# Complex attention scores: from two 64-row contractions to one over 128 rows

**Profile.** One profiled execution on the slowest core, in us unless ns is written; L12 is line 12 of the kernel. 1 busy time (PEld: TensorE's weight loads), 2 busy tenths in 40 slices (PEclk: granted clock), 3 DMA queues, 4 the chain that ended last, 5 costly groups with the idle time before them and its releaser, 6 DMA issues. The chain is left out here.

```text
span 3415.9 us, 42998 instructions
## 1 busy us (share of the span) xinstructions
PE 3223.0 (94%) x16784; PEld 2703.7 (79%) x16784; DVE 1389.0 (41%) x2270; ACT 970.6 (28%) x1558; POOL 208.1 (6%) x275
## 2 busy tenths in 40 slices
PE   9999999998999999997999999997999999668986
PEld 7888888887888888887999999997778887445565
DVE  3222222224411251135566656665121111498882
ACT  3111111114411351133333333332221121345432
POOL 4000000000111110120000000000000000000000
PEclk9999999999999999998999999998999999899998
DMA  5222222224633352354212221224323220211000
GB/s 167 75 77 77 76 75 77 77 92 134 175 96 98 107 174 75 98 154 148 98 72 75 98 98 57 91 98 147 149 103 125 111 80 25 111 70 56 31 31 7
DMA packets 121753, 323.11 MB, mean 95 GB/s; under 512 B 22464, under 2 KB 22480, under 8 KB 116048
## 3 DMA queue, kind: packets, MB, share of 16 engines
q1 hardware_dynamic: 96816, 240.23, 20.4%
q0 software_dynamic: 24864, 81.89, 8.1%
HBM read 219.31 MB, written 102.76 MB: 94 GB/s over the span
## 5 line engine op out<-in xcount | busy, mean ns | idle before, releaser
L41 PE MATMUL psum<-w_hi,x_hi 128*128 128x512 f32 x1152 | 449.2, 390 | 7.7 <-DVE w_lo L205 7.7
L42 PE MATMUL psum<-w_lo,x_hi 128*128 128x512 f32 x1152 | 449.1, 390 | 0.0
L43 PE MATMUL psum<-w_hi,x_lo 128*128 128x512 f32 x1152 | 448.9, 390 | 0.0
L41 PE MATMUL psum<-h_hi,w_hi 128*128 128x512 f32 x1024 | 400.7, 391 | 3.2 <-DVE s_lo L502 3.2
L42 PE MATMUL psum<-h_lo,w_hi 128*128 128x512 f32 x1024 | 399.3, 390 | 0.0
L43 PE MATMUL psum<-h_hi,w_lo 128*128 128x512 f32 x1024 | 399.3, 390 | 0.0
L205 DVE TENSOR_TENSOR w_lo<-w_raw,w_hi 128x512 fp32r<-128x512 f32 x144 | 99.0, 693 | 559.5 <-ACT w_hi L171 559.3
L475 DVE TENSOR_TENSOR w_lo<-w_raw,w_hi 128x512 fp32r<-128x512 f32 x176 | 121.6, 692 | 441.6 <-ACT w_hi L417 440.9
L171 ACT ACTIVATE w_hi<-w_raw 128x512 fp32r<-128x512 f32 x144 | 90.8, 631 | 602.9 <-PE psum L43 602.9
L41 PEld LDWEIGHTS psum<-w_hi,x_hi 128*128 128x128 f32 x1152 | 216.9, 188 | 52.8 <-DVE x_lo L220 7.7
L42 PEld LDWEIGHTS psum<-w_lo,x_hi 128*128 128x128 f32 x1152 | 216.9, 188 | 45.0
(11 more groups left out here) (238 smaller groups left out, 6112.5 us busy)
## 6 DMA issues: line engine op xcount, KB each, us to landing
w_raw<-in_w SPq DMA_DIRECT2D x320, 256.0 KB, 2.7
y_scratch<-y_rows POOLq DMA_DIRECT2D x64, 256.0 KB, 2.3
z<-y_scratch POOLq DMA_DIRECT2D x16, 1024.0 KB, 6.1
oT_scratch<-o_hi SPq DMA_DIRECT2D x16, 1024.0 KB, 4.0
oT_scratch<-o_lo SPq DMA_DIRECT2D x16, 1024.0 KB, 5.9
ri_in<-RI_scratch SPq DMA_DIRECT2D x8, 2048.0 KB, 7.9
sT_scratch<-s_hi POOLq DMA_DIRECT2D x60, 256.0 KB, 6.9
sT_scratch<-s_lo POOLq DMA_DIRECT2D x60, 256.0 KB, 8.2
```

Source lines behind the costliest of these rows:

```text
L41: pe.matmul(out, a_hi, b_hi, start=start, stop=False)
L42: pe.matmul(out, a_hi, b_lo, start=False, stop=False)
L43: return pe.matmul(out, a_lo, b_hi, start=False, stop=stop)
```

**Timings so far.**

| | us |
|---|---|
| time, median of 3 runs | 3420.15 |
| lowest and highest | 3417.87, 3421.19 |
| span of the profiled execution | 3415.9 |
| TensorE busy in it | 3223.0 (94%) |
| weight loads busy | 2703.7 (79%) |
| VectorE busy | 1389.0 (41%) |
| ScalarE busy | 970.6 (28%) |

**Task.**

```python
qr, qi = heads(sr @ Wq_r.T + bq_r), heads(si @ Wq_i.T + bq_i)
kr, ki = heads(sr @ Wk_r.T + bk_r), heads(si @ Wk_i.T + bk_i)
vr, vi = heads(sr @ Wv_r.T + bv_r), heads(si @ Wv_i.T + bv_i)
ar = einsum('bhnd,bhmd->bhnm', qr, kr) + einsum('bhnd,bhmd->bhnm', qi, ki)
ai = einsum('bhnd,bhmd->bhnm', qi, kr) - einsum('bhnd,bhmd->bhnm', qr, ki)
mag = sqrt(ar ** 2 + ai ** 2 + 1e-08) * HD ** (-0.5)
w = softmax(mag, axis=-1)
out_r, out_i = einsum('bhnm,bhmd->bhnd', w, vr), einsum('bhnm,bhmd->bhnd', w, vi)
attn_r = out_r @ Wo_r.T + bo_r
attn_i = out_i @ Wo_i.T + bo_i
```

**Change tried.** Queries and keys of a head now lie over all 128 lanes: the real part on 64 of them and the imaginary part on the other 64. A score needs one contraction; the second form of the keys (halves exchanged, one negated) is written by ScalarE from the first. Each eviction of a projection now writes two halves of 64 lanes. The weights of the imaginary projections have their halves exchanged on the host. The output tile groups its two kinds differently, so an eviction of the sums is one instruction instead of two, and the load of the outputs in the next stage becomes eight DMAs instead of two. The staging buffer for raw weights has two slots instead of four, in the attention and for the output weights of the next stage.

```diff
-def sum_pieces(psum, o, j):
+def sum_piece(psum, o, j):
     g, odd = j // 2, j % 2
-    for half in range(2):
-        lanes = slice(half * HD, (half + 1) * HD)
-        src = psum[lanes, j, :].rearrange("p (d n q) -> p d n q", n=N, q=32)
-        yield o[lanes, :, half ^ odd, :, g:BLK:2].rearrange("p n d q -> p d n q"), src
+    src = psum[:, j, :].rearrange("p (d n q) -> p d n q", n=N, q=32)
+    return o[:, odd, :, :, g:BLK:2].rearrange("p n d q -> p d n q"), src
+
+def head_halves(x, m, dt):
+    cross = m // 2
+    for side in range(2):
+        lanes = slice(side * HD, (side + 1) * HD)
+        yield lanes, x[lanes, 2 * dt + (side ^ cross)]
...
-        split = WeightSplit(chip, "c_w", [t["ri"][:, i, :, :].rearrange("p c f -> p (c f)") for i in range(4)], [
+        split = WeightSplit(chip, "c_w", [t["stage"][:, i, :] for i in range(2)], [
...
-        q_r = [sb(f"q_r_{part}", [P, DT, N, BLK], F32R) for part in ("hi", "lo")]
-        q_i = [sb(f"q_i_{part}", [P, DT, N, BLK], F32R) for part in ("hi", "lo")]
-        k3 = [sb(f"k3_{part}", [P, DT, 3, N, BLK], F32R) for part in ("hi", "lo")]
+        q = [sb(f"q_{part}", [P, H, N * BLK], F32R) for part in ("hi", "lo")]
+        k = [sb(f"k_{part}", [P, 2, H, N * BLK], F32R) for part in ("hi", "lo")]
...
-        o = [sb(f"o_{part}", [P, N, 2, DT, BLK], F32R) for part in ("hi", "lo")]
+        o = [sb(f"o_{part}", [P, 2, N, DT, BLK], F32R) for part in ("hi", "lo")]
...
             def scores(i):
-                pe.wait_ge(neg_done, 4 * (i + 1))
+                pe.wait_ge(turned_done, 8 * (i + 1))
...
-                    for d in range(2):
-                        dt = 2 * dtp + d
-                        for n, (q, first) in enumerate(((q_r, 1), (q_i, 0))):
-                            for x, y in ((0, 0), (0, 1), (1, 0)):
-                                for odd in range(2):
-                                    lanes = slice(odd * HD, (odd + 1) * HD)
-                                    ks = k3[y][lanes, dt, first:first + 2].rearrange("p c n q -> p c (n q)")[:, :, g::2]
-                                    mm = pe.matmul(bank[:, 2 * jj + odd, 256 * d:256 * d + 256],
-                                                   group(q[x][lanes, dt], g), ks,
-                                                   start=(n, x, y) == (0, 0, 0), stop=(n, x) == (1, 1))
-                                    if (d, n, x) == (1, 1, 1):
-                                        mm.then_inc(score_done, 1)
+                        for d in range(2):
+                            h = 2 * (2 * dtp + d) + odd
+                            qs = [q[x][:, h, g::2] for x in range(2)]
+                            ks = [k[x][:, :, h, g::2] for x in range(2)]
+                            mm = mm3(pe, bank[:, j, 256 * d:256 * d + 256], qs[0], qs[1], ks[0], ks[1], True, True)
+                        mm.then_inc(score_done, 1)
...
             def projections_hi(b):
...
-                    for d in range(2):
-                        dt = 2 * pair + d
-                        a = act.activation(dest(0, m, dt), bank[:, j, d * 256:(d + 1) * 256], ACT.Identity,
-                                           bias=bqk[:, m, dt:dt + 1])
+                    for side in range(2):
+                        for d in range(2):
+                            dt = 2 * pair + d
+                            lanes, dst = dest(0, m, dt)[side]
+                            a = act.activation(dst, bank[lanes, j, d * 256:(d + 1) * 256], ACT.Identity,
+                                               bias=bqk[lanes, m, dt:dt + 1])
                     a.then_inc(proj_hi, 1)
+
+            def turned_keys(b):
+                for x, done in ((0, proj_hi), (1, proj_lo)):
+                    for pair in range(2):
+                        act.wait_ge(done, 8 * b + 7 + pair)
+                        for side, sign in ((0, -1.0), (1, 1.0)):
+                            lanes, other = (slice(y * HD, (y + 1) * HD) for y in (side, 1 - side))
+                            act.activation(k[x][lanes, 1, 4 * pair:4 * pair + 4, :],
+                                           k[x][other, 0, 4 * pair:4 * pair + 4, :].bitcast(F32),
+                                           ACT.Copy, scale=sign).then_inc(turned_done, 1)
...
             projections_hi(0)
+            turned_keys(0)
             values_copy(0)
             with act.Fori(0, NBLK - 1) as i:
                 softmax(i)
                 projections_hi(i + 1)
+                turned_keys(i + 1)
                 sums_hi(i)
                 values_copy(i + 1)
...
             def projections_lo(b):
...
-                    for d in range(2):
-                        dt = 2 * pair + d
-                        a = dve.scalar_tensor_tensor(out=dest(1, m, dt), in0=bank[:, j, d * 256:(d + 1) * 256],
-                                                     scalar=bqk[:, m, dt:dt + 1], in1=dest(0, m, dt).bitcast(F32),
-                                                     op0=ALU.add, op1=ALU.subtract)
+                    for side in range(2):
+                        for d in range(2):
+                            dt = 2 * pair + d
+                            (lanes, hi), (_, lo) = dest(0, m, dt)[side], dest(1, m, dt)[side]
+                            a = dve.scalar_tensor_tensor(out=lo, in0=bank[lanes, j, d * 256:(d + 1) * 256],
+                                                         scalar=bqk[lanes, m, dt:dt + 1], in1=hi.bitcast(F32),
+                                                         op0=ALU.add, op1=ALU.subtract)
                     a.then_inc(proj_lo, 1)
-                    if m == 3:
-                        dve.wait_ge(proj_lo, 8 * b + j + 1)
-                        for x in range(2):
-                            k_i, k_n = (k3[x][:, 2 * pair:2 * pair + 2, c].rearrange("p d n q -> p d (n q)") for c in (0, 2))
-                            dve.tensor_scalar(k_n, k_i.bitcast(F32), -1.0, None, ALU.mult).then_inc(neg_done, 1)
...
             def load_o(n, half, is_first):
...
                 for part in range(2):
-                    sp.dma_start(o[half][part][:, :, :, :, :].rearrange("p b e d q -> p b (e d q)").bitcast(F32),
-                                 t["oT"][part, half * 8:half * 8 + 8, :, n].rearrange("b p e d q -> p b (e d q)"))\
-                        .then_inc(o_loaded[half], 16)
-
-            split.load(sp, 4)
+                    for side in range(2):
+                        lanes = slice(side * HD, (side + 1) * HD)
+                        for e in range(2):
+                            sp.dma_start(o[half][part][lanes, :, e, :, :].rearrange("p b d q -> p b (d q)").bitcast(F32),
+                                         t["oT"][part, half * 8:half * 8 + 8, lanes, e ^ side, n]
+                                         .rearrange("b p d q -> p b (d q)")).then_inc(o_loaded[half], 16)
+
+            for j in range(2, 5):
+                split.load(sp, j)
             sp.wait_ge(t["o_stored"], 32 * (NBLK // 2 + 1))
             load_o(0, 0, True)
             load_w(0)
```

More of the change, by code:

```diff
@@ L716, in dest @@
         def dest(x, m, dt):
-            return (q_r[x][:, dt], k3[x][:, dt, 1], q_i[x][:, dt], k3[x][:, dt, 0])[m].rearrange("p n q -> p (n q)")
+            return list(head_halves(k[x][:, 0] if m % 2 else q[x], m, dt))
         consts_loaded = chip.sem("c_consts_loaded")
@@ L725, in attention @@
         proj_lo = chip.sem("c_proj_lo")
-        neg_done = chip.sem("c_neg_done")
+        turned_done = chip.sem("c_turned_done")
         score_done = chip.sem("c_score_done")
@@ L760, in store_o @@
                 for part in range(2):
-                    sp.dma_start(t["oT"][part, i].rearrange("p n e d q -> p (n e d q)"),
-                                 o[part][:, :, :, :, :].rearrange("p n e d q -> p (n e d q)").bitcast(F32))\
+                    sp.dma_start(t["oT"][part, i].rearrange("p a n d q -> p (a n d q)"),
+                                 o[part][:, :, :, :, :].rearrange("p a n d q -> p (a n d q)").bitcast(F32))\
                         .then_inc(o_stored, 16)
@@ L779, in _ @@
             sp.wait_ge(split.lo_done, 12)
-            for j in range(4):
+            for j in range(2):
                 t["d_split"].load(sp, j)
@@ L819, in scores @@
             def scores(i):
-                pe.wait_ge(neg_done, 4 * (i + 1))
+                pe.wait_ge(turned_done, 8 * (i + 1))
                 for jj in range(4):
                     g, dtp = jj // 2, jj % 2
-                    for j in (2 * jj, 2 * jj + 1):
+                    for odd in range(2):
+                        j = 2 * jj + odd
                         if j < 4:
@@ L893, in sums_hi @@
                     act.wait_ge(sum_done, 4 * i + j + 1)
-                    for dst, src in sum_pieces(bank, o[0], j):
-                        a = act.activation(dst, src, ACT.Copy)
-                    a.then_inc(sum_hi, 1)
+                    dst, src = sum_piece(bank, o[0], j)
```

(33 more changed lines are left out.)

**Outcome.** Change in run time: +0.67%.

The changed kernel takes 3442.19 us (median of 4 runs, 3441.81 to 3443.76) against 3420.03 us before (median of 4); the ratio is 1.0067, with a 95% interval of 1.0055 to 1.008. It became slower by about 22 us, where 66 us of gain were forecast. The profiled execution's span is 3440.5 us, 24.6 us more than before.

A forecast was written before the change was run, and what follows sets the result against it. The prediction took TensorE's matmul streaming to bound each attention block. From 85 us gained it took 7 for stores, 4 for the last block and 8 for output weights: 66 us, so 3353 us, between 3336 and 3385.

The forecast's parts named there:

- the two halves of a pair do not overlap: Attention scores: 64-row pairs run in turn, so 48 matmuls at 0.12 us free 5.3 us a block, 85 us over 16.
- lose 4 us of its gain: Last attention block: the softmax chain ends last, which loses 4 us of the gain.
- the ring and the hand-over: Output weights through two slots: the 8.7 us wait roughly doubles and the outputs load later; 8 us lost.
- The extra work of ScalarE and VectorE: Each attention block: half evictions and turned keys add 16 us on ScalarE, about 8 us on VectorE, expected to hide.
- The way to end slower: Attention blocks: VectorE halves and key copies delay the next scores, 6.6 us lost a block, about 3525 us; slower 0.05.
- A second step: Between attention blocks: the later output store meets the next block's loads, giving back about 0.5 us a block, 7 us.

**Why the prediction was wrong.**

The forecast was 3353 us, 66 us faster; the kernel became 22 us slower (3442.19 against 3420.03 us). The main cause is that the new score matmuls, from which 85 us were to come, gave almost nothing back: one of them begins every 0.23 us, as a pair of the old ones did, and not every 0.12 us. What then made the kernel slower is mainly the ring of staging slots for raw weights, cut from four to two: put into the kernel before by itself, it took that from 3419.2 to 3439.63 us.

**The step that failed: "the two halves of a pair do not overlap".** The prediction saw a pair of 64-row score matmuls begin every 0.23 us and a 128-row projection matmul of 256 columns every 0.12 us, and concluded that the halves ran one after the other. They ran side by side. With only one half of each pair issued in the kernel before, a single 64-row matmul still began every 0.23 us, at the same granted clock of 1.00. What sets 0.23 us is how the moving operand is read: the keys at every second float32, the operand of the projections in a row. With the keys of the changed kernel read in a row, and everything else kept, the same 128-row matmul began every 0.12 us. So the two things compared differed in two respects, rows and stride, and the stride explains all of it. The profile before had the sign: the 64-row matmul lasted 0.41 us and the projection matmul 0.28 us, for as many columns at the same clock. Halves that ran in turn at 0.115 us each would leave these 0.13 us without a reason.

Fewer matmuls (48 instead of 96 a block) at twice the spacing leave a block at 48.99 us instead of 49.22 us. That is a gain of 3.4 us over the 15 distances between the blocks, where 85 us were forecast over 16 blocks.

Part 3 (Packing small matmuls) of the Trainium skill's page "TensorE: Matmul & The Clock Gate" says that matmuls on different row groups of the array run at the same time; this case agrees (0.23 us for one half, 0.23 us for both, at a granted clock of 1.00). The Trainium skill's page "SBUF — State Buffer", Specifications (TRN2), asks for two hits in a 16-byte line for full bandwidth. Every second float32 makes two hits, so by the two hits the stride would be free; the runs show 0.23 against 0.12 us, and the measurement decides.

**What makes it slower.** The times at which the stages are reached, from four traces (us from the start). The third column is the changed kernel with four slots given back to the ring, the fourth the kernel before with the ring cut to two slots and nothing else of the change:

| | before | changed | changed, four slots | before, two slots |
|---|---|---|---|---|
| last split of projection weights begins | 1579.7 | 1590.1 | 1577.2 | 1589.3 |
| first score matmul | 1597.4 | 1614.7 | 1601.9 | 1608.7 |
| last output store issued | 2366.9 | 2376.8 | 2363.8 | 2378.4 |
| first bias product of the next stage | 2371.7 | 2388.1 | 2376.1 | 2390.0 |
| first product with the outputs | 2393.1 | 2415.9 | 2398.8 | 2411.4 |
| first interaction product | 2419.8 | 2442.5 | 2425.6 | 2437.2 |
| end of the span | 3415.9 | 3440.5 | 3424.0 | 3437.8 |

- The first block starts its scores 17.3 us later. With two slots, each load of raw weights waits until an earlier piece is split, and ScalarE has to split all twelve before it evicts the first projections. The ring alone, put into the kernel before, delays the first scores by 11.3 us. With four slots given back, the changed kernel is still 4.5 us late; there TensorE waits for an eviction of the queries, so this is put down to the doubled evictions, which no run undid. TensorE's waits there were 10.4, 5.0 and, with both, 15.6 us: they nearly add up.
- The 15 distances and the shorter end of the last block give back 7.4 us (17.3 to 9.9 us behind at the last output store), 3.4 and 4.0 us of it. At that end four output evictions stand in place of eight; the prediction had this block lose 4 us of its gain.
- The output weights arrive 6.5 us later behind that store. Three of their four weight loads are now issued after the attention, before it was one; the others ran under its last block. The two-slot ring alone did the same (11.6 us from the store to the first bias product, 11.3 in the changed kernel, 4.8 before).
- The outputs cost 6.4 us more: TensorE waits 7.2 us for them. Their load is issued later, when the ring lets the issuing engine go (2388.4 us instead of 2370.0 us), but that alone does not do it: with the ring alone the load was issued at 2390.4 us, and the first product with the outputs stood 21.4 us behind the first bias product, as before. The changed kernel loads them in eight DMAs instead of two, and while these ran the DMAs moved 207 GB/s, against 392 GB/s with the two. With four slots the eight were issued at 2369.6 us and the wait was 2.0 us. So it takes both, the late issue and the slower load; no run changed the eight DMAs alone.
- The rest, 1.9 us, lies in the stages behind. This part lasted between 996.1 us (before) and 1000.6 us (the ring alone) in the four traces, and no run tells why.

In time, the ring alone took the kernel before to 3439.63 us (ratio 1.0051, 1.0035 to 1.0068). Giving the changed kernel four slots took it to 3427.39 us (1.0022, 1.0013 to 1.0032). What is left there, 8.1 us of the span, is by the table 4.5 us before the first scores, 7.5 us at the output weights, which no run here brought back under the last block, 1.3 us at the outputs and 2.4 us behind, less 7.6 us that the blocks give back.

**The term that was too small: the ring and the hand-over.** The prediction lost 8 us at the hand-over and nothing at the start of the attention. It had the waits doubling where they stood, but not that a weight load in the first block holds up evictions in ScalarE's order; that cost 11.3 us with the ring alone. At the hand-over the loss measured 12.9 us: 6.5 us for the output weights, and 6.4 us for the outputs, whose eight slower DMAs the prediction put at nothing.

**What was right.** The extra work of ScalarE and VectorE was sized well (464 to 481 ns for a half eviction, 1058 ns for a turned copy), and in the steady blocks it hides: TensorE waits for neither between the first and the last block. The way to end slower that the prediction named, each block losing 6.6 us because the further work of VectorE and ScalarE stands between the projections and the next scores, did not happen: a block became 0.23 us shorter.

**A second step would have failed too.** The prediction took about 0.5 us a block for the output store meeting the next block's loads. In the changed kernel TensorE waits for these loads only ahead of the first block, and the scores still last 11.2 us. With the keys read in a row and the scores at 5.6 us, TensorE waited 3.3 us for the activations in nearly every block, and the first projections then ran at a granted clock of 0.57 for about 4 us. A block lasted 48.97 us on average, where 44 us were forecast, and that kernel took 3436.21 us, only 6 us less than the changed one. So even at the pace that the prediction gave the matmul, most of its gain would not have come. The stores are issued 0.9 us ahead of the scores in the changed kernel, because the turned keys stand before the output evictions on ScalarE; before, they were issued 6.4 us ahead. The low part of the activations landed 7.8 us after its issue, with the keys in a row too, instead of 4.4 us before (medians). That the store ahead of them is what slows these loads is read from the trace; it was not undone in a run.

**What to carry to other kernels.**

Before a matmul's pace is taken from another one, compare the operands' strides as well as their shapes. The distance of starts alone does not tell two matmuls in turn from two side by side; here the longer duration of a single one, at the same clock and for the same number of columns, was the sign that it did not stream at the other's pace. The score matmul, bound by a strided moving operand, gained nothing from going from 64 to 128 rows, since the two halves had already run side by side. Reading that operand in a row halved its pitch, but then the loads of the next block ended last, so both have to be priced. A smaller staging ring should be priced at its first fill and at each hand-over, in the order of the engine that empties it, and not in the steady state. A transfer that is cut into more DMAs should be priced anew.

**What the runs showed of the hardware.**

- Reading the moving float32 operand at every second element sets a pace of 0.23 us for 256 columns, with 64 rows, with 128 rows and with two times 64 rows side by side. In the run with single halves that pace stayed 0.23 us while the granted clock was 0.50 (1.2 GHz). A matmul with a contiguous moving operand took 0.12 us at 1.00 (2.4 GHz) and 0.21 us at 0.50. So the strided pace did not change with the granted clock.
- With half of each pair left out, the clock fell without any wait: TensorE was busy throughout, with single 64-row matmuls, and the granted clock went from 1.00 to 0.50 about 5 us into them. The pairs before, at the same pace, kept 1.00. The projections that followed began every 0.21 us until the clock rose again, and the kernel, with half of the score work left out, became 34 us slower (3453.47 us).
- With the keys read in a row, a wait of 3.3 us for a DMA behind 5.6 us of scores was followed by about 4 us at a granted clock of 0.57.
- Under the load of the outputs the DMAs moved 207 GB/s where it was eight DMAs of 512 KB, and 392 GB/s where it was two of 2048 KB.
